# One kind of attention score at a time for four graphs, a new order of the graph steps over the tile slots, and a lag of 6 groups

### What does this kernel compute?

```python
# graph layer, residual
h = layernorm(x)
e_k = leaky(einsum('bid,bjd->bij', h * a_k, h))        # k = 0..3
alpha = sigmoid(where(adj == k + 1, e_k, -inf))        # no kind: alpha is 0
x = x + einsum('bij,bjd->bid', alpha, h) + bias
# expert layer, residual
h = layernorm(x)
probs = softmax(h @ gate_w + gate_b)                   # 16 experts
top_probs, top_idx = top_k(probs, 2), scaled to sum 1
x = x + sum over the two of  top_prob * (silu(h @ w1[e]) * (h @ w2[e])) @ w3[e]
```

### Which lines change?

The scores are made per kind for all four graphs: E0 to E3, each with four fp32 matmuls of 128 columns, into one of two halves of bE by turns. The first kind is put into `sel` by one addition of a penalty (0 or -1e30, from the adjacency), the other three by copy_predicated over 512 columns; GpSimd's memset of `sel` is gone. OUT and T2 write into bE, not bT. The semaphore of the dispatch is split in one for the first choices (D0, D1) and one for the second (D2, D3). All steps have new places in ORDER, and LAG is 6.

```diff
-LAG = 7
+LAG = 6
...
-        ORDER = [("F", 0), ("T1", 0), ("EVA", 0), ("RA", 3), ("NB", 1), ("MIX", 5), ("LIST", 4), ("D3", 4),
-                 ("F", 1), ("EVB", 0), ("MIX", 5),
-                 ("F", 2), ("EVC", 0), ("MIX", ALL), ("GT", 3),
-                 ("F", 3), ("MASK", 0), ("E01", 0), ("H2A", 2), ("H2B", 2), ("LROW", 4), ("PREF", 3),
-                 ("F", 4), ("SLOT", 3), ("LISTB", 4), ("CP01", 0), ("MIX", ALL), ("PADS", 4), ("HX", 2), ("T2", 2),
-                 ("H2T", 2), ("D0", 3),
-                 ("F", 5), ("OUT", 1), ("E23", 0), ("ADJ", -1), ("NX", -2), ("MIX", ALL), ("D1", 3), ("H1A", -1),
-                 ("F", 6), ("X1", 1), ("CP23", 0), ("MIX", 3), ("H1B", -1), ("LOG", 2), ("D2", 3),
-                 ("F", 7), ("MIX", ALL), ("LG", 2), ("NY", 1), ("TANH", 0), ("LOAD", 0)]
...
+        ORDER = [("F", 0), ("T1", 0), ("LISTB", 3), ("X1", 1), ("MIX", ALL), ("NY", 1), ("LOG", 2), ("EVA", 0), ("D2", 3),
+                 ("F", 1), ("LOAD", 0), ("E0", 0), ("EVB", 0), ("NB", 1), ("MIX", 8), ("D3", 3), ("PADS", 3),
+                 ("F", 2), ("E1", 0), ("EVC", 0), ("LG", 2), ("RA", 2), ("CP0", 0), ("MIX", ALL), ("HX", 2),
+                 ("F", 3), ("E2", 0), ("CP1", 0), ("MIX", ALL), ("H2A", 1),
+                 ("F", 4), ("E3", 0), ("PREF", 2), ("CP2", 0), ("MIX", ALL), ("GT", 2), ("H2B", 1), ("ADJ", -1),
+                 ("F", 5), ("CP3", 0), ("SLOT", 2), ("MIX", ALL), ("H1A", -1),
+                 ("F", 6), ("T2", 1), ("LIST", 2), ("MIX", ALL), ("MASK", -1), ("TANH", 0), ("D0", 2),
+                 ("F", 7), ("OUT", 0), ("LROW", 2), ("NX", -2), ("MIX", ALL), ("H2T", 1), ("H1B", -1), ("D1", 2)]
+
+        FIRST_ORDER = [step for step in ORDER if step[0] != "F"]
+        for at in range(len(FIRST_ORDER) - 1, -1, -1):
+            if FIRST_ORDER[at][0] in ("T1", "E0", "E1", "E2", "E3", "T2", "LROW"):
+                FIRST_ORDER.insert(at, ("WARM", 10))
...
-                if step == "T1":
-
-                    wait(pool, s_lk, u)
-                    apart(pool)
-                    nc.gpsimd.memset(sel[:, :], NEG).then_inc(s_clr, 1)
...
-                if step in ("E01", "E23"):
-
-                    wait(pe, s_sc, u + 1)
-                    pair = 0 if step == "E01" else 1
-                    wait(pe, s_sel, (u * 2 + pair) * KINDS)
-                    for g in (2 * pair, 2 * pair + 1):
-                        nc.tensor.matmul(bE[:, g % 2, :], hT[:, g * P:(g + 1) * P], sc[:, g, :, :].rearrange("p k i -> p (k i)"),
-                                         start=True, stop=True).then_inc(s_e, 1)
+                if step in ("E0", "E1", "E2", "E3"):
+
+                    k = int(step[1])
+                    wait(pe, s_sc, u * KINDS + k + 1)
+                    if k == 0:
+                        wait(pe, s_x1, u)
+                    elif k == 1:
+                        wait(pe, s_h2T, u - 1)
+                    wait(pe, s_sel, u * KINDS + k - 1)
+                    for g in range(GB):
+                        last = nc.tensor.matmul(bE[:, k % 2, g * P:(g + 1) * P], hT[:, g * P:(g + 1) * P], sc[:, k, g * P:(g + 1) * P],
+                                                start=True, stop=True)
+                    last.then_inc(s_e, 1)
...
                     if step == "H2A":
-                        act.wait_ge(s_ln, (u + 3) * NORM + NORM)
-                        wait(act, s_disp[b], s * (2 * GB * 16))
+                        act.wait_ge(s_ln, (u + 2) * NORM + NORM)
+                        wait(act, s_d0[b], s * (GB * 16))
...
                 if step == "HX":
                     wait(act, s_h2, u + 1)
+                    wait(act, s_d1[b], s * (GB * 16))
...
-            def select(s, b, pair):
+            def select(s, b, k):
...
+                wait(dve, s_e, u * KINDS + k + 1)
+                if k == 0:
+                    wait(dve, s_lk, u)
+                    wait(dve, s_mask, u + 1)
+                    v.tensor_tensor(sel, bE[:, 0, :], pen[:, :], ALU.add).then_inc(s_sel, 1)
+                else:
+                    wait(dve, s_sel, u * KINDS + k)
                     apart(dve)
...
+                    v.copy_predicated(sel, mask[:, k - 1, :], bE[:, k % 2, :]).then_inc(s_sel, 1)
...
                 if step == "MASK":
                     wait(dve, s_adjb, u + 1)
-                    for k in range(KINDS):
-                        last = v.tensor_single_scalar(mask[:, k, :], adjb[:, :], float(k + 1), ALU.is_equal)
+                    wait(dve, s_sel, u * KINDS)
+                    v.tensor_scalar(pen[:, :], adjb[:, :], 1.0, NEG, ALU.not_equal, ALU.mult)
+                    for k in range(1, KINDS):
+                        last = v.tensor_single_scalar(mask[:, k - 1, :], adjb[:, :], float(k + 1), ALU.is_equal)
```

More of the change, by code:

```diff
@@ L74, in build @@
         hT = sb("hT", [P, GB * P])
-        sc = sb("sc", [P, GB, KINDS, P])
-        mask = sb("mask", [P, KINDS, GB * P], U16)
+        sc = sb("sc", [P, KINDS, GB * P])
+        mask = sb("mask", [P, KINDS - 1, GB * P], U16)
+        pen = sb("pen", [P, GB * P])
         sel_lk = sb("sel_lk", [P, 2 * GB * P])
@@ L157, in build @@
         s_mask = sem("masks")
-        s_clr = sem("sel_cleared")
         s_e = sem("e_ready")
@@ L179, in build @@
         s_list = sem("list_appended")
-        s_disp = [sem(f"dispatched{b}") for b in range(2)]
+        s_d0 = [sem(f"first_choices_dispatched{b}") for b in range(2)]
+        s_d1 = [sem(f"second_choices_dispatched{b}") for b in range(2)]
         s_padi = sem("pad_slots")
@@ L238, in build @@
[L238 to L244, removed]
@@ L245, in build @@
-        NORMS = ("NB",)
+        ORDER = [("F", 0), ("T1", 0), ("LISTB", 3), ("X1", 1), ("MIX", ALL), ("NY", 1), ("LOG", 2), ("EVA", 0), ("D2", 3),
[6 more added lines that the diff above has]
+                 ("F", 7), ("OUT", 0), ("LROW", 2), ("NX", -2), ("MIX", ALL), ("H2T", 1), ("H1B", -1), ("D1", 2)]
@@ L250, in walk @@
             for b in range(2):
-                for step, back in (FIRST_ORDER if last < (LAG - 1) // 2 else ORDER):
+                for step, back in (FIRST_ORDER if last < LAG // 2 else ORDER):
                     if step == "F":
@@ L261, in walk @@
                     lo, hi = 2 * first + at, 2 * last + at
-                    if hi >= 0 and lo < (GROUPS + 1 if step in NORMS else GROUPS):
+                    if hi >= 0 and lo < GROUPS:
                         fn(step, s + at // 2 if at // 2 else s, at % 2, None)
@@ L292, in build @@
         ROWS = (2 * GB + 1) * E
-        scv = sc[:, :, :, :].rearrange("p g k i -> p (g k i)")
+        scv = sc[:, :, :].rearrange("p k n -> p (k n)")
         yin = [v_.rearrange("p (g c d) -> p g c d", g=GB, c=2)
@@ L318, in early_load @@
                 if q == FIRST_SUM:
-                    sp.wait_ge(s_e, G)
+                    sp.wait_ge(s_e, KINDS * GROUPS)
                     sp.wait_ge(s_tanh, GROUPS)
@@ L371, in body @@
                     if (c + TPG * LAG) % TPG == 0:
-                        if not (isinstance(s, int) and u - 4 > GROUPS):
-                            wait(sp, s_list, u - 4)
+                        if not (isinstance(s, int) and u - 3 > GROUPS):
+                            wait(sp, s_list, u - 3)
                             apart(sp)
-                            wait(sp, s_disp[1 - b], (s - 2 + b) * (2 * GB * 16))
-                        if isinstance(s, int) and u == GROUPS + 4:
+                            wait(sp, s_d0[b], (s - 1) * (GB * 16))
+                            apart(sp)
+                            wait(sp, s_d1[b], (s - 1) * (GB * 16))
+                        if isinstance(s, int) and u == GROUPS + 3:
                             sp.wait_ge(s_pads, 16 * E)
@@ L450, in body @@
                             out=xs[:, :], out_offset=bass.IndirectOffsetOnAxis(ap=slot[b][:, n:n + 1], axis=0),
-                            in_=hx[b][:, n * ROW:(n + 1) * ROW], in_offset=None).then_inc(s_disp[b], 16)
+                            in_=hx[b][:, n * ROW:(n + 1) * ROW], in_offset=None).then_inc((s_d0 if n < GB else s_d1)[b], 16)
                 if step == "PADS" and isinstance(s, int) and u == GROUPS - 1:
@@ L481, in body @@
                     wait(pe, s_h, u + 1)
-                    wait(pe, s_x1, u - 1)
+                    wait(pe, s_sc, u * KINDS)
                     for g in range(GB):
@@ L498, in body @@
                         pe.wait_ge(s_bias, 8)
-                    wait(pe, s_h2T, u)
-                    nc.tensor.matmul(bT[:, :], ones[:, :], bias3[:, :], start=True, stop=False, skip_group_check=True)
+                    wait(pe, s_sel, u * KINDS + KINDS - 1)
+                    nc.tensor.matmul(bE[:, 0, :], ones[:, :], bias3[:, :], start=True, stop=False, skip_group_check=True)
                     wait(pe, s_al, u + 1)
                     for g in range(GB):
-                        last = nc.tensor.matmul(bT[:, g * D:(g + 1) * D], al[:, g * P:(g + 1) * P], hN[b][:, g * D:(g + 1) * D],
```

(53 more changed lines are left out.)

### Where does the old version spend its time?

The page is one execution under the profiler, slowest core; times in us unless marked ns, Lnnn a source line. Parts: engine busy times, 40 slices in busy tenths (PEclk is TensorE's granted clock), DMA queues, the critical chain, the costliest instruction groups (busy, mean ns, idle before and its releaser), DMA issues.

```text
span 875.6 us, 23015 instructions
## 1 busy us (share of the span) xinstructions
PE 737.6 (84%) x4455; PEld 498.9 (57%) x4456; DVE 583.0 (67%) x2980; ACT 580.8 (66%) x1426; POOL 562.9 (64%) x596
## 2 busy tenths in 40 slices
PE   5788679999998999999999999999998795099940
PEld 4566446666665666666666666666665573066620
DVE  5676867777776777777777777777776442045636
ACT  3554567777777777777777777777776564056730
POOL 2015536777767777777777777777777777746640
PEclk9998889999999999999999999999999999589975
DMA  8512123333333333333333333332222222189958
GB/s 303 171 53 65 53 76 93 99 98 99 97 94 97 97 97 97 97 97 98 98 97 97 97 97 97 97 98 86 75 74 81 77 77 70 52 257 314 313 182 342
DMA packets 78257, 104.08 MB, mean 119 GB/s; under 512 B 16000, under 2 KB 52864, under 8 KB 77936
## 3 DMA queue, kind: packets, MB, share of 16 engines
q1 hardware_dynamic: 56208, 59.06, 24.0%
q0 software_dynamic: 17376, 35.90, 11.4%
q10 hardware_dynamic: 4608, 8.39, 2.5%
HBM read 57.97 MB, written 45.32 MB: 118 GB/s over the span
## 4 chain that ended last, share of the span: by engine, by line
PE 32%; issue 20%; POOL 16%; DMA 11%; ACT 8%; DVE 3%; SPq 2%; ACTq 1%; POOLq 1%; DVEq 0%
PE bH L586 11%; POOL dispatched L449 9%; DMA dispatched<-hx,slot 7%; PE bO L597 6%; POOL expert_rows L464 6%; PE bE L492 5%; ACT hx L630 3%; PE bXH L578 3%; PE bT L503 2%; POOL dispatched L456 2%; PE bXH L574 2%; PE bT L511 2%; DMA al_h2T<-expert_rows 1%; ACT sc L625 1%; PE bR L519 1%
## 5 line engine op out<-in xcount | busy, mean ns | idle before, releaser
L464 POOL DMA_INDIRECT expert_rows<-yo,xg x271 | 268.7, 992 | 125.4 <-issue 76.0
L449 POOL DMA_INDIRECT dispatched<-hx,slot x256 | 256.2, 1001 | 104.4 <-issue 82.2
L586 PE MATMUL bH<-w,xh 128*128 x542 | 282.3, 603 | 0.5 <-DVE hid L1019 0.3
L597 PEld LDWEIGHTS bO<-w3s,xh 128*128 128x128 f32 x1084 | 161.0, 192 | 142.1 <-issue 139.2
L1019 DVE TENSOR_TENSOR hid<-sl,bH 128x256 f32<-128x256 f32 x271 | 113.6, 419 | 132.1 <-ACT sl L701 121.5
L697 ACT ACTIVATE xh<-bXH 128x384 f32<-128x384 f32 (+1 forms) x274 | 134.3, 490 | 71.2 <-PE bXH L578 58.5
L597 PE MATMUL bO<-w3s,xh 128*128 x1084 | 168.5, 278 | 3.6 <-issue 1.8
L860 DVE COPY_PREDICATED sel_lk<-mask,bE 128x256 f32<-128x256 uint16 x256 | 113.1, 442 | 59.4 <-PE bE L492 40.0
L492 PE MATMUL bE<-sc,hT 128*128 128x512 f32 x256 | 127.6, 622 | 17.3 <-ACT hT L645 14.1
L701 ACT ACTIVATE sl<-bH 128x256 f32<-128x256 f32 x271 | 105.7, 390 | 43.4 <-PE bH L586 40.3
L574 PE MATMUL bXH<-ident,xg 128*128 128x128 f32 x271 | 79.2, 292 | 44.2 <-DMA xg<-dispatched 31.9
(11 more groups left out here) (110 smaller groups left out, 921.3 us busy)
## 6 DMA issues: line engine op xcount, KB each, us to landing
xg<-dispatched SPq DMA_DIRECT2D x271, 65.0 KB, 1.9
xall<-in_x SPq DMA_DIRECT2D x32, 256.0 KB
adji<-in_adj_t SPq DMA_DIRECT2D x32, 256.0 KB
sc<-expert_rows SPq DMA_DIRECT2D x16, 512.0 KB
out_x<-xall ACTq DMA_DIRECT2D x32, 256.0 KB
expert_rows<-yo,xg POOLq DMA_INDIRECT x271, 2.2
w<-in_w SPq DMA_DIRECT2D x1, 4096.0 KB, 14.9
dispatched<-hx,slot POOLq DMA_INDIRECT x256
```

The costliest lines, as they stand in the source:

```text
L449: nc.gpsimd.indirect_dma_start(out=xs[:, :], out_offset=bass.IndirectOffsetOnAxis(ap=slot[b][:, n:n + 1], axis=0), in_=hx[b][:, n * ROW:(n ...
L464: nc.gpsimd.indirect_dma_start(out=y[:, :], out_offset=bass.IndirectOffsetOnAxis(ap=xg[o % RING][:, D:D + 1].bitcast(U32), axis=0), in_=yo ...
L586: nc.tensor.matmul(bH[h_ % 2][:, :], xh[h_ % 2][:, 0:P], w12[:, bass.ds(e * (2 * HID), 2 * HID)], start=True, stop=True).then_inc(s_hp, 1)
L597: last = nc.tensor.matmul(bO[:, 0:D], xh[(c - 1) % 2][:, (1 + h) * P:(2 + h) * P], w3s[:, bass.ds(e * (2 * D) + h * D, D)], start=(h == 0) ...
```

### How fast was the old version?

| what | us |
|---|---|
| median of three runs | 877.02 (873.13 to 877.85) |
| the profiled execution's own time | 877.35 |
| its span in the trace | 875.6 |
| TensorE busy | 737.6 (84%) |
| VectorE busy | 583.0 (67%) |
| ScalarE busy | 580.8 (66%) |
| GpSimd busy | 562.9 (64%) |
| TensorE busy from 400 to 550 us | 143.04 of 150, granted clock 1.00 |
| TensorE busy from 740 to 770 us | 2.94 of 30 |

### What did the forecast say?

It took TensorE and GpSimd's equally long store stream as nearly full, with a wait loop through ScalarE's hx write as the gap. 877 less 16 us (groups) and 15 us (lag) gave 846 us, range 824 to 868.

### Faster or slower?

Faster: a run takes 5.4% less time than it did.

The kernel after takes 829.16 us (824.37 to 829.77) against 875.37 us (873.13 to 877.85) for the kernel before, timed beside it: a ratio of 0.9463, 95% interval 0.9422 to 0.9504. The profiled span went from 875.6 to 822.6 us. The profiled execution of the kernel after was the fastest of its four, 824.37 us, so that the spans differ by 53.0 us where the medians differ by 46.2 us.

A forecast was written before the change was run, and what follows sets the result against it.

The forecast's parts named there:

- this loop: Mid-kernel: ScalarE's hx write idles 14.2 us for the dispatch's landing, the next dispatch follows from it; split waits and earlier stores open it.
- the saving per walk: Mid-kernel, graph stage beside expert tiles: about 20.8 us per group from 21.4, 0.6 us saved in about 26 groups, 16 us.
- The memset: In GpSimd's stream mid-kernel: the change also takes away the memset of 0.54 us.
- The lag: At the start: lag 6 takes out one walk without tiles, some 17 us each there; about 15 us more go.
- The short score matmuls: On TensorE: 32 short passes per group replace 8 long ones, costing between nothing and 1.1 us per group.
- The slower outcome: TensorE is the limit; short matmuls cost 1.1 us in 26 groups, reordered steps stall as long again: about 890 us, chance 0.08.
- The pads: At the end: sixteen pad stores, 20 us in a row, stay on the path, with a few more tiles to cover them.

### Why the time came out inside the range, and which term was too small

**What was forecast, and the main cause.** Faster was forecast, 846 us in 824 to 868; 829.16 us was measured. The main cause is that GpSimd's queue of indirect stores, about as long as TensorE's work, lost two stops together: the memset, and the wait for ScalarE's writes into hx (the buffer that rows are dispatched from), which in turn waited for the landing of stores that had only just been issued. In the kernel before, splitting the wait alone gave 869.75 us and removing the memset alone 872.29 us, where the kernel before took 877; both together gave 847.63 us. That is 30 us, more than twice the 8 and 5 us of the single edits added up. From 400 to 550 us, GpSimd's waits for the copy into hx and for VectorE's queue were 7.0 us in the kernel before, 7.1 us with either edit alone and 2.9 us with both; the finished kernel has none. Conversely, the finished kernel with only the memset put back took 846.96 us, and with only the joint wait put back 923.88 us. Why one edit alone leaves the waits as long is not shown.

**GpSimd's queue accounts for the walk** (one pass over the list of steps). The stores start 1.27 us apart, so sixteen take 20.3 us. To that come, per walk, the memset's 0.4 us and the lengthening of stores over 0.967 us, from their mean lengths of 400 to 550 us: 8 x (1.008 - 0.967) = 0.3 us before, 8 x (0.994 - 0.967) = 0.2 us after, and 8 x (1.021 + 0.989 - 2 x 0.967) = 0.6 us with the memset put back. Before, seven waits for hx of 1.0 us, where the plain gap is 0.3, add 0.7 us. The sums are 21.7 us before, 20.5 us after and 21.3 us with the memset back; the walks measured 21.98, 20.51 and 21.41 us, within 0.3 us of them. In the kernel after, TensorE is full as well (148.68 of 150 us), so neither engine alone can be called its limit.

**The step that the prediction had right.** It read the queue as nearly as long as the walk, and ScalarE's wait of 14.2 us in 150 before its write of hx as the gap in it, from stores issued just ahead of the write. The trace after shows no wait there, and TensorE went from 95% to 99% busy. Opening this loop was not enough by itself, though: with the wait split alone in the kernel before, ScalarE's idle time was gone and only 8 us were gained. How far a landing lies behind its store shows at the last store of pad rows in the kernel before. It starts at 761.88 us and is busy for 0.97 us, and in the chain it lands 2.30 us after its start, so 1.3 us after its record on GpSimd ends:

```profile
761.88 2.30 DMA dispatched<-padx,pslot
```

By the Trainium skill, Perfetto Trace Analysis, section "DMA Instruction — SWDGE (GPSIMD)", the profile's end of such an instruction is the end of descriptor generation and not of the transfer. The trace agrees, with these 1.3 us between the two.

**The step that was mis-sized: the saving per walk.** The prediction put it at 0.6 us (21.4 to 20.8 us) in 26 walks, 16 us; it was 1.47 us (21.98 to 20.51). Of the 0.87 us that were missing, 0.58 us is the old walk: it was counted as 7 groups in a 150 us window, whose 111 stores are 6.9 groups, and the mean over 24 walks was longer still. The other 0.29 us is the new walk. The memset was named but given no price of its own; put back alone into the finished kernel it cost 0.9 us a walk and 17.8 us in all. Of the 0.9 us, 0.40 us is the memset in the queue, and most of the rest is stores that were longer in that run.

**The lag.** It was put at 15 us, from the start alone. With the lag of 7 the finished kernel took 839.43 us, so the lag is worth 10.3 us by the medians, 15.2 us by the two spans. By the spans the start gained 17.8 us and the stretch from the first pad store to the end 11.4 us (143.2 to 131.8), while the middle lost 13.2 us, as 25 walks with both graphs and tiles took 512.7 us where 24 took 499.5. The prediction left out both the loss and the gain at the end, and that they nearly cancel is luck.

**The short score matmuls.** They were put at nothing to 1.1 us a group. They cost 4.23 us a group against 3.87 us, 0.36 us more. The slower outcome, TensorE stalled by the new order, did not come; but it was close at hand, since the new order without the split wait is 95 us slower than with it. Its price of 890 us does not follow from its own terms: 1.1 us in 26 groups, twice, less the lag's 15 us, gives 877 + 57 - 15 = 919 us.

**The pads.** The sixteen stores of pad rows at the end were expected to be covered by a few more tiles. They were not: TensorE stood still for 26.8 us around them in the kernel after, where it had stood still for 30.7 us. What the prediction put at nothing is that the pad step itself stands earlier in the new order. The first pad store came 76.4 us after the last group's first graph step (T1) in place of 96.7 us. In the finished kernel with a lag of 7 it came after 75.6 us, so this gain is not the lag's.

**What stays open.** Between the kernel before with both local edits (847.63 us, lag 7) and the finished kernel at lag 7 (839.43 us) lie some 8 us. They belong to the new order of steps, the scores per kind and the other tile that OUT and T2 write together, which were not tried apart. By the two traces, whose spans differ by 7.8 us, the finished kernel's way from the last T1 to the first pad store is 18.4 us shorter (75.6 against 94.0 us) and the stretch behind it 11.7 us longer (143.2 against 131.5 us), which leaves 6.7 us; the walks are 5.1 us shorter and the start 4.0 us longer. So the earlier pad step may be most of it, which no run shows by itself.

### What carries over to other kernels?

Add up each engine's queue with the gaps between its instructions, not only its busy time: in the kernel after, GpSimd at 76% busy was full, because each indirect store of 0.97 us takes 1.27 us of it. When two stops stand in such a queue, taking out one may show little, as the 8 and 5 us here against 30 us for both; try both together before you drop either. A wait that covers two halves of a buffer is worth splitting by what each writer overwrites, and a new order of steps should be judged together with the waits that it was made for.

### What did the runs show of the hardware?

Some stores on GpSimd that run beside VectorE's making of the penalty and the masks are longer. In the finished kernel with the memset put back, the store at 458.76 us took 1.86 us in place of 0.97, and VectorE's timeline has these at the same time:

```profile
458.77 0.41 DVE L1013 TENSOR_SCALAR pen<-adjb 128x512 f32<-128x512 bf16 x1
459.10 0.68 DVE L1015 TENSOR_SCALAR mask<-adjb 128x512 uint16<-128x512 bf16 x3
```

In the kernel after the store at 447.29 us, with the penalty begun at 447.51, took 1.36 us. In that window it is so in every other walk only. In the walk ahead the penalty began at 426.43 us, three quarters of a us into a store, and neither this store nor the next was longer.

```profile
425.68 0.97 POOL L457 DMA_INDIRECT expert_rows<-yo,xg  x1 [0.30 <-issue]
426.95 0.96 POOL L457 DMA_INDIRECT expert_rows<-yo,xg  x1 [0.30 <-issue]
```

In the kernel before, stores of 1.25 us, as at 403.45, stand beside other VectorE work than the masks. The Trainium skill, SBUF — State Buffer, section "Who interferes with whom", says that VectorE in a two-port mode and GpSimd exclude each other from a shared pair of ports for a whole instruction. The longer stores agree with that, but no view here shows the mode of an instruction and no run took the masks away, so that it is a reading and not shown.

The memset of 0.55 us held the stores up by only 0.40 us, as it began without a gap behind a store and the next store came 0.17 us behind it and not 0.30. And four 128-column fp32 passes cost scarcely more than one of 512 columns, 4 x 0.132 = 0.53 us against 0.48 us at the full granted clock.
